# One image read per pair, shifted rows copied inside SBUF, and a branch moved in the setup

### What does this kernel compute?

```python
p = x.reshape(B, IN_CH, GRID, PATCH, GRID, PATCH)
p = p.transpose(0, 2, 4, 1, 3, 5).reshape(B, N, IN_CH * PATCH * PATCH)
h = p @ W_embed + b_embed + sin_positional_encoding(N, HIDDEN)[None]
...
for i in range(3):
    hw = h @ W_gcn[i]
    agg = hw * snorm
    agg = agg.at[:, dst].add(hw[:, src] * enorm)
    h = jax.nn.relu(agg + b_gcn[i])
return h @ W_out + b_out
...
h = _L0_tok_ref(...)
h = jnp.concatenate([h, txt], axis=1)
h = h + _L0_attn_ref(_layernorm(h, axis=-1), ...)
h = h + _L0_ffn_ref(_layernorm(h, axis=-1), ...)
```

### Which lines change?

Each image part is read once, into the first 48 rows of `xt`; the other 48 rows are filled by one copy inside SBUF, shifted by four pixels, which waits until the six parts have landed. The GpSimd queue no longer reads images. On TensorE the branch on far edges is taken up before the embedding is folded, and both sides hold the folding and their own counting. The tables of the first two passes get other slots; those of the later passes stay. In the diff most of the table for the first attention is left out, as are the tables of the first graph layers and of the weight preparation.

```diff
@@ -48,6 +48,7 @@
 PER = UNITS // 4
 RING = 4
 QUARTERS = UNITS // 2
+SHIFT_AT = 9
 TURNS = tuple(t for u in range(UNITS)
               for t in ((("unit", u), ("fold", (u // PER - 1) % 4)) if u % PER == 1 else (("unit", u),)))
 REACH = GRID
@@ -109,50 +110,50 @@
 )
 
 FIRST_PIXELS = (
-    (("pixels", "act", 0, 49), ("pixels", "act", 1, 54), ("pixels", "act", 2, 58), ("pixels", "act", 3, 64),
-     ("pixels", "act", 4, 75), ("pixels", "act", 5, 76), ("pixels", "act", 6, 77), ("pixels", "act", 7, 77),),
-    (("pixels", "act", 0, 53), ("pixels", "act", 1, 59), ("pixels", "act", 2, 59), ("pixels", "act", 3, 61),
-     ("pixels", "act", 4, 61), ("pixels", "act", 5, 61), ("pixels", "act", 6, 62), ("pixels", "act", 7, 62),),
+    (("pixels", "act", 0, 75), ("pixels", "act", 1, 86), ("pixels", "act", 2, 86), ("pixels", "act", 3, 86),
+     ("pixels", "act", 4, 90), ("pixels", "act", 5, 90), ("pixels", "act", 6, 90), ("pixels", "act", 7, 90),),
+    (("pixels", "act", 0, 45), ("pixels", "act", 1, 47), ("pixels", "act", 2, 59), ("pixels", "act", 3, 62),
+     ("pixels", "act", 4, 62), ("pixels", "act", 5, 62), ("pixels", "act", 6, 63), ("pixels", "act", 7, 63),),
 )
 FIRST_GRAPH = (
-    (("node_copy", "dve", 0, 4), ("aggregate", "pe", 0, 17), ("graph_relu", "act", 0, 32),
-     ("node_mix", "pe", 1, 20), ("node_copy", "act", 1, 39), ("aggregate", "pe", 1, 20),
...
-    ("ln_sum", "dve", 0, 9), ("ln_sub", "dve", 0, 25), ("ln_square", "act", 0, 3), ("ln_var", "dve", 0, 32),
-    ("ln_rstd", "pool", 0, 9), ("ln_apply", "dve", 0, 32), ("x1_turn", "pe", 0, 23), ("x1_copy", "act", 0, 15),
-    ("keys", "pe", 0, 27), ("keys_max", "dve", 0, 36), ("keys_exp", "act", 0, 16), ("keys_turn", "pe", 0, 47),
...
+    ("ln_sum", "dve", 0, 9), ("ln_sub", "dve", 0, 15), ("ln_square", "act", 0, 0), ("ln_var", "dve", 0, 41),
+    ("ln_rstd", "pool", 0, 0), ("ln_apply", "dve", 0, 46), ("x1_turn", "pe", 0, 2), ("x1_copy", "act", 0, 25),
+    ("keys", "pe", 0, 4), ("keys_max", "dve", 0, 46), ("keys_exp", "act", 0, 29), ("keys_turn", "pe", 0, 11),
...
@@ -353,10 +354,9 @@
         s_b2 = sem("expert_biases_turned")
         s_gbias = sem("gate_bias_row_set")
         s_fold2 = sem("fold_matrix_set")
-        s_xpool = sem("image_parts_by_pool")
 
         counts = {
-            "x_in": 192, "pixels": 2 * RUN, "txt_in": 32, "embedded": 2, "mixed": 4, "nodes": 6,
+            "x_in": 96, "x_shift": 16, "pixels": 2 * RUN, "txt_in": 32, "embedded": 2, "mixed": 4, "nodes": 6,
             "aggregated": 6, "graph": 6, "tokens_ps": 2, "tokens": 3, "stat": 7, "centred": 2, "squared": 3,
             "variance": 3, "rstd": 3, "normed": 3, "x1_turned": 2, "x1T_ready": 2, "keys_ps": 1, "kmax": 1,
             "kexp": 1, "keys_turned": 2, "keys_ready": 2, "kx_ps": 1, "kx_ready": 1, "kq_ps": 1, "kq_ready": 2,
@@ -398,13 +398,19 @@
 
             return F[:, i, :].bitcast(F16)
 
-        def load_image_part(q, p, part, landed=None):
-
-            sh, b, c = part // 6, part // 3 % 2, part % 3
+        def load_image_part(q, p, part):
+
+            b, c = part // CH, part % CH
             src = x[2 * p + b:2 * p + b + 1].rearrange("o c (i h) w -> (o c) h i w", h=PATCH)
-            r = PATCH * (CH * (2 * sh + b) + c)
-            q.dma_start(xt[r:r + PATCH, :, 0:GRID * PATCH - RUN * sh], src[c, :, :, RUN * sh:]
-                        ).then_inc(landed or sems["x_in"], 16)
+            r = PATCH * part
+            q.dma_start(xt[r:r + PATCH], src[c]).then_inc(sems["x_in"], 16)
+
+        def shift_image(q, p):
+
+            n = GRID * GRID * PATCH
+            after(q, "x_in", p + 1, 0)
+            flat_x = xt[:].rearrange("p i w -> p (i w)")
+            q.dma_start(flat_x[KE // 2:KE, 0:n - RUN], flat_x[0:KE // 2, RUN:n]).then_inc(sems["x_shift"], 16)
 
         block = ctx.enter_context(nc.Block())
 
@@ -481,8 +487,8 @@
                         load_text(ahead)
                     if not last:
                         after(sp, "pixels", ahead, 2 * RUN)
-                parts = iter(range(12 if ahead else 6) if ahead is not None and not last else ())
-                for part in itertools.islice(parts, 2 if ffn is not None else 12):
+                parts = iter(range(2 * CH) if ahead is not None and not last else ())
+                for part in itertools.islice(parts, 2 if ffn is not None else 2 * CH):
                     load_image_part(sp, ahead + 1, part)
                 for k in range(RING, QUARTERS):
                     if ffn is not None:
@@ -491,6 +497,8 @@
                             load_text(ahead)
                     for part in itertools.islice(parts, 1):
                         load_image_part(sp, ahead + 1, part)
+                    if ahead is not None and not last and k == (SHIFT_AT if ffn is not None else RING):
+                        shift_image(sp, ahead + 1)
                     if tail and k == 11:
                         store(ffn - 1, 1)
                 if ffn is not None:
@@ -584,19 +592,20 @@
                 m = mm(F[0:TB, 3, 0:3 * TB], ones16[:], hot[:, 1, j, 4 * TB:], start=(j == 0), stop=(j == EC - 1))
             m.then_inc(s_degs, 1)
 
-            pe.wait_ge(s_wemb, 16 * 9)
-            for w in range(RUN):
-                t = tr(F[:, 0, KE * w:KE * (w + 1)], wemb[:, w, :], ident[0:KE, 0:KE])
-            t.then_inc(s_fold_ps, 1)
-            pe.wait_ge(s_posb, 1)
-            for t in range(NB):
-                m = mm(O[0:TB, 0, D * t:D * (t + 1)], pos[:, TB * t:TB * (t + 1)], wg[0:D, 0, 0:D], start=True, stop=True)
-            m.then_inc(s_posx_ps, 1)
-            pe.wait_ge(s_fold, 1)
-            pe.wait_ge(s_reach, 3)
-            for w in range(RUN):
-                m = mm(F[0:KE, 1, 128 * w:128 * (w + 1)], wembT[:, w, :], wg[:, 0, :], start=True, stop=True)
-            m.then_inc(s_fold_ps, 1)
+            def fold_embedding():
+                pe.wait_ge(s_wemb, 16 * 9)
+                for w in range(RUN):
+                    t = tr(F[:, 0, KE * w:KE * (w + 1)], wemb[:, w, :], ident[0:KE, 0:KE])
+                t.then_inc(s_fold_ps, 1)
+                pe.wait_ge(s_posb, 1)
+                for t in range(NB):
+                    m = mm(O[0:TB, 0, D * t:D * (t + 1)], pos[:, TB * t:TB * (t + 1)], wg[0:D, 0, 0:D], start=True, stop=True)
+                m.then_inc(s_posx_ps, 1)
+                pe.wait_ge(s_fold, 1)
+                pe.wait_ge(s_reach, 3)
+                for w in range(RUN):
+                    m = mm(F[0:KE, 1, 128 * w:128 * (w + 1)], wembT[:, w, :], wg[:, 0, :], start=True, stop=True)
+                m.then_inc(s_fold_ps, 1)
 
             def spread_roots():
                 pe.wait_ge(s_ddiag, 1)
@@ -614,31 +623,36 @@
                        start=False, stop=False, skip_group_check=True)
                 return m
 
-            for j in range(EC):
-                if j == EC // 2:
-                    spread_roots()
-                pe.wait_ge(s_src, j + 1)
-                for t in range(NB - 1):
-                    m = count(near_count(t), t, j, *window(t), first=t % 3 == 0)
-            m.then_inc(s_cnt, NB - 1)
-            pe.wait_ge(s_posx, 2)
-            for j in range(EC):
-                m = count(near_count(NB - 1), NB - 1, j, *window(NB - 1))
-            m.then_inc(s_cnt, 1)
-
-            pe.wait_ge(s_fold, 2)
-            embed(0, 0)
-            embed(0, 1)
-
             pe.wait_ge(s_far, 1)
             far_pe = pe.value_load(far[0:1, 0:1], min_val=0, max_val=1)
             with pe.If(far_pe):
+                fold_embedding()
+                spread_roots()
+                pe.wait_ge(s_src, EC)
+                pe.wait_ge(s_posx, 2)
                 for q in range(2 * NB):
                     if q >= 4:
                         pe.wait_ge(s_adj, q - 3)
                     for j in range(EC):
                         m = count(T[0:TB, q % 4, 0:HALF], q // 2, j, HALF * (q % 2), HALF * (q % 2 + 1))
                     m.then_inc(s_cnt, 1)
+            with pe.Else():
+                fold_embedding()
+                for j in range(EC):
+                    if j == EC // 2:
+                        spread_roots()
+                    pe.wait_ge(s_src, j + 1)
+                    for t in range(NB - 1):
+                        m = count(near_count(t), t, j, *window(t), first=t % 3 == 0)
+                m.then_inc(s_cnt, NB - 1)
+                pe.wait_ge(s_posx, 2)
+                for j in range(EC):
+                    m = count(near_count(NB - 1), NB - 1, j, *window(NB - 1))
+                m.then_inc(s_cnt, 1)
+
+            pe.wait_ge(s_fold, 2)
+            embed(0, 0)
+            embed(0, 1)
 
             pe.wait_ge(s_posx, 2)
             pe.wait_ge(s_dinv, 2)
@@ -855,6 +869,7 @@
             act.copy(wembT.rearrange("p w k -> p (w k)"), F[:, 0, 0:KE * RUN]).then_inc(s_fold, 1)
             act.wait_ge(s_fold_ps, 2)
             act.copy(wemb[:].rearrange("p w d -> p (w d)"), F[0:KE, 1, :]).then_inc(s_fold, 1)
```

(49 more changed lines are left out.)

### What did one profiled run look like?

One profiled execution on the slowest core, in us unless ns is written; L12 is line 12 of the kernel. 1 busy time (PEld: TensorE's weight loads), 2 busy tenths in 40 slices (PEclk: granted clock), 3 DMA queues, 4 the chain that ended last, 5 costly groups with the idle time before them and its releaser, 6 DMA issues.

```text
span 874.2 us, 17567 instructions
## 1 busy us (share of the span) xinstructions
PE 736.8 (84%) x6770; PEld 543.4 (62%) x6770; DVE 546.6 (63%) x905; ACT 457.2 (52%) x794; POOL 417.3 (48%) x324
## 2 busy tenths in 40 slices
PE   5748766799899979999799969997999988978893
PEld 3747655576667656776567646775577655645562
DVE  6205534647775768568565858576856895677644
ACT  0223524356755658555754646555855655535572
POOL 4010211155556545566345725564556655665664
PEclk9678885799999989999799989999999999979997
DMA  8683251577447761877177754766242314221640
GB/s 98 90 94 41 30 61 21 108 113 110 96 106 113 118 90 53 143 118 121 34 141 106 114 85 96 119 116 95 55 115 78 89 53 118 77 88 35 172 145 20
DMA packets 64163, 80.30 MB, mean 92 GB/s; under 512 B 26802, under 2 KB 47050, under 8 KB 64074
## 3 DMA queue, kind: packets, MB, share of 16 engines
q1 hardware_dynamic: 61954, 75.89, 46.8%
q0 software_dynamic: 1344, 2.38, 2.7%
q10 hardware_dynamic: 776, 0.80, 0.7%
HBM read 74.86 MB, written 4.18 MB: 90 GB/s over the span
## 4 chain that ended last, share of the span: by engine, by line
PE 46%; DVE 18%; DMA 12%; issue 11%; POOL 6%; SPq 4%; ACT 3%; POOLq 0%; DVEq 0%; ACTq 0%
PE expert_ps L795 12%; PE expert_ps L825 11%; DMA xt<-in_x 9%; PE front L572 5%; DVE shared L1282 4%; POOL st L1338 3%; PE front L691 3%; SPq L406 2%; DMA wg<-in_L_tok_W_gcn 2%; PE expert_ps L838 2%; POOL shared L1352 2%; PE front L725 2%; DVE shared L1230 2%; PE front L737 2%; PE expert_ps L610 2%
## 5 line engine op out<-in xcount | busy, mean ns | idle before, releaser
L1352 POOL TENSOR_TENSOR shared<-shared 128x408 f32<-128x408 f32 x224 | 260.5, 1163 | 242.2 <-DVE shared L1282 231.8
L946 ACT ACTIVATE shared<-expert_ps,b1s 128x408 f32<-128x408 f32 x512 | 287.0, 600 | 155.3 <-PE expert_ps L795 151.7
L795 PE MATMUL expert_ps<-shared 128*64 128x408 f16 x2048 | 249.2, 353 | 31.8 <-ACT shared L946 30.3
L825 PE MATMUL expert_ps<-shared,w2s 128*64 128x204 f32 x2048 | 229.9, 348 | 6.8 <-DVE shared L1282 3.9
L1282 DVE SCALAR_TENSOR_TENSOR shared<-expert_ps,b2p,shared 128x408 f32<-128x408 f32 x256 | 160.7, 638 | 94.3 <-PE expert_ps L825 61.9
L825 PEld LDWEIGHTS expert_ps<-shared,w2s 128*64 128x64 f32 x2048 | 147.2, 142 | 56.3 <-DVE shared L1282 11.7
L795 PEld LDWEIGHTS expert_ps<-shared 128*64 128x64 f16 x2048 | 97.3, 112 | 114.2 <-ACT shared L946 67.9
L1338 POOL TENSOR_TENSOR st<-st,mhalf 102x16 f32<-102x16 f32 x24 | 77.1, 3213 | 126.0 <-DVE st L1118 126.0
L691 PE MATMUL front<-adj,shared 112*128 112x168 f32 (+2 forms) x384 | 61.3, 318 | 10.5 <-ACT shared L898 10.4
L691 PEld LDWEIGHTS front<-adj,shared 112*128 112x128 f32 x384 | 57.3, 208 | 17.8 <-issue 17.7
L874 ACT COPY px<-xt 96x448 f32<-96x448 f32 (+1 forms) x64 | 55.6, 906 | 23.8 <-DMA xt<-in_x 23.8
(11 more groups left out here) (187 smaller groups left out, 830.1 us busy)
## 6 DMA issues: line engine op xcount, KB each, us to landing
shared<-gates_d SPq DMA_DIRECT2D x256, 204.0 KB, 4.4
xt<-in_x SPq DMA_DIRECT2D x45, 196.0 KB
xt<-in_x SPq DMA_DIRECT2D x36, 192.5 KB
out<-alone SPq DMA_DIRECT2D x16, 204.0 KB
xt<-in_x POOLq DMA_DIRECT2D x12, 192.5 KB, 12.3
gates_d<-shared SPq DMA_DIRECT2D x8, 102.0 KB, 2.3
xt<-in_x ACTq DMA_DIRECT2D x3, 196.0 KB
shared<-in_L_ffn_w SPq DMA_DIRECT2D x1, 512.0 KB, 5.5
```

The source lines that it names most:

```text
L795: m = mm(Z[r, n % 2, 0:GROUP], w1s[:, part, e, r], x2T[:, par, g // 2, GROUP * (g % 2):GROUP * (g % 2 + 1)], start=(part == 0), stop=(part ...
L825: m = mm(O[D * e:D * (e + 1), turn % 2, r], w2s[:, 2 * ep + e, :], hid[:, (n - 1 + e) % 4, r], start=True, stop=True)
L946: act.activation(hid[:, n % 4, :], Z[:, n % 2, 0:GROUP], ACT.Relu, bias=b1s[:, n % EXPERTS:n % EXPERTS + 1]).then_inc(sems["hidden"], 1)
L1352: tt(acc[:, g % 2], acc[:, g % 2], tmp[:, (7 * g + ep) % TMPS], ALU.add).then_inc(sems["added"], 1)
```

### How fast was the old version?

| what | before |
|---|---|
| median of 3 runs | 865.13 us (864.07 to 873.5) |
| profiled execution, its own time | 875.99 us |
| span of the profile | 874.2 us |
| busy: TensorE matmul, VectorE, ScalarE, GpSimd | 736.8, 546.6, 457.2, 417.3 us |
| bytes moved by DMA | 80.30 MB |
| image transfers: SyncE, GpSimd, ScalarE queues | 81, 12, 3 |
| share of the chain that ended last: TensorE, VectorE, DMA, issue | 46%, 18%, 12%, 11% |

### What was expected?

Three stretches were taken to count: setup, the first pass with attention, and passes loading an image pair while experts run. Savings of 8 + 3 + 15 = 26 us gave 839 us, range 820 to 858.

### What happened to the run time?

Change in run time: -4.3%.

The changed kernel took 833.77 us (median of 4 runs, 828.51 to 845.83) against 869.32 us before (4 runs, 864.07 to 874.34): a ratio of 0.9572, with a 95% interval of 0.947 to 0.9673, or 35.5 us by the medians. Timed once more beside other variants it took 834.82 us against 875.67, a ratio of 0.9585 (0.9479 to 0.9691).

A forecast was written before the change was run, and what follows sets the result against it.

The forecast's parts named there:

- The sum: Whole kernel: savings of 8 + 3 + 15 = 26 us, giving 839 us.
- The five passes with loads: Passes loading an image pair while experts run: ScalarE's image waits, about 4 us each, should vanish; counted 15 us in all.
- the discount: Same five passes: each wait of about 4 us counted as 3, since idle time differed by only 1.9 us.
- The branch: Setup, TensorE: far-edge branch of 13.13 us moved into 8.6 us of idle wait for graph weights; 8 us counted.
- The first attention pass: ScalarE's image wait there, its copy standing ahead of the transposes, goes; 3 us counted because VectorE's chains end close by.
- The new slots: Changed slot tables of the first passes: counted as nothing.
- The way to the other side: SBUF copy delays gate spreads 6 us in each of five passes, first pass costs 5: 892 us; slower given 0.08.

### Why was the prediction right in the end and wrong in its parts?

The main cause of the 35.5 us is the change to the image reads. The kernel with the reads changed alone (each part read once, the shifted rows copied inside SBUF) took 837.27 us against 834.82 with the whole change and 875.67 before (ratios 0.96 and 0.9585). It works in two places: the five passes that load a pair while experts run, 25.5 us in the profiles, and the setup with the first attention pass, 13.7 us up to the first expert product on the chain that ended last. A profile is one execution, so both sizes are rough: a second profile of a kernel with the former reads in those passes, the one with the branch moved alone, is only 18 us longer there than the changed kernel, and a second profile of the former setup, from the kernel whose twelve reads are issued earlier only in the later passes, ends it at 58.96 us instead of 66.69.

**The sum.** Forecast were 26 us and 839 us; measured were 35.5 us and 833.77 us, inside the range of 820 to 858. The sum is low mainly since its largest term was mis-sized, and that the setup came out near its 8 us is in part luck: what was forecast from the branch came from the reads.

**The five passes with loads: forecast 15 us, measured 18 to 25.5.** The mechanism was right: ScalarE's copy, in order with the experts' activations, waited 3.3 to 5.8 us for the image in four of them, and after the change it does not. (In the fifth, which the forecast took for a wait of the same size, it had waited only 0.8 us.) The step that failed is the discount. The prediction read from a pass with loads (95.60 us, TensorE busy 85.72) and one without (86.20, 78.18) that idle time differs by only 1.9 us, and so gave each wait 3 us. The pass without loads was the wrong yardstick: it has some 70 matmuls fewer and stands idle for 8 us without any wait for an image. The pass with loads that waited 0.8 us took 89.20 us before the change, with TensorE busy 83.69 us at a granted clock of 1.00, so 3.9 to 6.7 us less than the four others. And busy time is no fixed amount of work: behind the wait TensorE's matmuls ran at the lower clock level, and that loss was booked as busy. After the change a pass takes 88.3 us at a granted clock of 1.00 instead of 0.95, with busy time down to 83.7 us for the same matmuls. So of the 7.3 us that this pass gained, 2 were hidden in busy time and 5 were gaps. The Trainium skill, "TensorE: Matmul & The Clock Gate", section "HAM oscillation — how this bites in real kernels", says that a TensorE which is left waiting is throttled and starts its next work at half the clock. The trace agrees: before the change groups of eight matmuls took 1.57 us instead of 0.86 behind a gap of 6.23 us, and with the image made late in the changed kernel they did so behind one of 1.87 us.

**Earliness or fewer transfers.** The gain needs both. With half the reads but the copy inside SBUF issued four spreads of the gates later, the five passes took 459.5 us; with all twelve reads issued earlier, 460.3 us, while VectorE waited 20.3 us for the gates on the same queue; with half the reads and early, 442.5 us; with the former reads, 460.4 and 467.9 us in two profiles. In the one pass in which twelve early reads held up the gates by only 0.8 us, it took 88.3 us, as after the change. Halving the reads is what lets the image land early without holding up the gates; other spacings of the twelve reads were not tried.

**The branch: forecast 8 us, and in the whole change no measurable part.** That the branch on the far edges stood on the path with 13.13 us was right, and moved alone it gave a ratio of 0.9909 (0.9859 to 0.996). The step that failed is that the reads' own effect on the setup was put at nothing: the two pay for the same stretch. With fewer reads at the start the graph weights land at 19.09 us instead of 26.3 (23.63 in the profile with the branch moved alone), so there is less idle time to hide the branch in, and 9.79 us of it show. With the reads changed and the branch at its old place it cost 2.84 us and the setup ended at 53.45 us, with it moved at 55.05, before at 66.69 and 58.96. Whether the halved transfers did this or that GpSimd's queue no longer reads images was not separated.

**The first attention pass: forecast 3 us, measured 2.0** (13.7 us at the first expert product on the chain less 11.6 at the end of the setup; 4.7 by the first expert activation, at 143.9 us instead of 160.2), no more than profiles of one program differ. **The new slots: counted as nothing**, and with the former tables of the first two passes the changed kernel took 841.41 us, ratio 0.964 (0.9555 to 0.9725), not to be told from the whole change.

**The way to the other side**, that the large copy would hold up the gate spreads in the queue they share, did not come: the copy landed in 9.6 us (median), and VectorE's wait for the gates was 5.0 us in the whole execution, in one place behind the passes with loads, against 5.2 us before.

### What carries over to other kernels?

Here gaps of 1.87 and 6.23 us on TensorE cost their own length and then some 5 to 6 us of matmuls at the lower clock; compare passes by their length and granted clock, not by idle time alone, since the second cost stands in the busy column, and take as the yardstick a pass of the same work without the wait. When a transfer comes late on a queue that serves others too, issue fewer transfers and then issue them earlier: here either alone moved the wait or left it. Two savings ahead of the same point in the setup are not added until each has been measured with the other in place.

### What did the runs show of the hardware that was not expected?

The same skipped branch code cost TensorE 13.13 us before and 2.84 us with the reads halved, at the same place in the program. It cost 7.11 us in the kernel with the twelve reads issued earlier, whose program is that of before up to its first pass with experts, so one setup shows 13.13 and 7.11 us in two executions. Moved ahead of the folding, it cost 11.8 us in the changed kernel and 12.1 us when moved alone. The Trainium skill, "Runtime: NRT & Kernel Launch", section "Instruction fetch mechanics", says that a taken branch whose target lies outside the window held on chip makes the engine fetch that code before it goes on. The trace agrees that TensorE stands still there; what sets the length stays open. It does not follow the busy share of the DMA engines, which was 0.96 in the stall of 13.13 us, 1.07 in that of 7.11 and 0.58 in that of 2.84.

In the changed kernel with the image made late, a wait of ScalarE of 0.9 us went with a pass 3.6 us longer (91.9 against 88.3): TensorE's gap grew from 0.84 to 1.87 us, and the matmuls behind it ran at the lower clock level for some 6 us.
